# Row maxima of six pairs of attention units taken by one VectorE instruction each

## The edit

Twelve of the units, in six pairs (7 and 8, 10 and 11, 18 and 19, 22 and 23, 33 and 34, 43 and 44), no longer have a maximum instruction each. In SCHEDULE, `max2.g` stands where `max.g` stood, and `max.(g+1)` is removed. The instruction waits until the scores of both units are done, reads both slots (they are adjacent in PSUM) in one tensor_reduce with an output of 128 x 2, and signals both maxima at its end. The exponentials stay one per unit.

```diff
-max.7 rest.3 tok_product>6 max.8 store_q.2 exp.7 add_maps w_quant.1 store_parts.2 max.9 exp.8 load_raw.3 score.10 add_tokens
-load_raw.4 exp.9 score.11 load_feed.3 a_stats.4 middle.3 turn_q.1>6 load_raw.5 invert.0.0 max.10 scale_q.0.0
-load_feed.1 score.12 move_q.1 max.11 proj_q.3>7 exp.10 a_mean.4 a_eps.4 exp.11 w_max.2 a_rstd.4 score.13 take_q.3
+max2.7 rest.3 tok_product>6 store_q.2 exp.7 add_maps w_quant.1 store_parts.2 max.9 exp.8 load_raw.3 score.10 add_tokens
+load_raw.4 exp.9 score.11 load_feed.3 a_stats.4 middle.3 turn_q.1>6 load_raw.5 invert.0.0 max2.10 scale_q.0.0
+load_feed.1 score.12 move_q.1 proj_q.3>7 exp.10 a_mean.4 a_eps.4 exp.11 w_max.2 a_rstd.4 score.13 take_q.3
...
-max.18 exp.17 weigh.0.0.0>7 max.19 exp.18 score.20 w_max.3 weigh.0.0.1 high.4 score.21 max.20 store_q.4 exp.19
+max2.18 exp.17 weigh.0.0.0>7 exp.18 score.20 w_max.3 weigh.0.0.1 high.4 score.21 max.20 store_q.4 exp.19
...
-w_inverse.3 low.4 max.22 move_sums.0.0 score.24 w_abs.2 weigh.0.1.0>7 max.23 w_norm.3 exp.22 store_parts.4
+w_inverse.3 low.4 max2.22 move_sums.0.0 score.24 w_abs.2 weigh.0.1.0>7 w_norm.3 exp.22 store_parts.4
...
-score.33 w_add.3 move_q.2 invert.1.1 max.32 score.34 load_v.3 turn_w.2>6 max.33 exp.32 scale_q.1.1 max.34 exp.33
+score.33 w_add.3 move_q.2 invert.1.1 max.32 score.34 load_v.3 turn_w.2>6 max2.33 exp.32 scale_q.1.1 exp.33
...
-exp.42 score.44 max.43 weigh.1.1.4 w_abs.5 max.44 score.45 w_quant.4 turn_q.3>7 exp.43 c_mean.0 max.45 exp.44
+exp.42 score.44 max2.43 weigh.1.1.4 w_abs.5 score.45 w_quant.4 turn_q.3>7 exp.43 c_mean.0 max.45 exp.44
...
+            def score_max_pair(g):
+
+                qi, n = units[g]
+                assert units[g + 1] == (qi, n + 1) and g % SLOTS + 1 < SLOTS
+                dve.wait_ge(s_done, g + 2)
+                first = 2 * BANK * (g % SLOTS)
+                both = ps[:, first:first + 4 * BANK].rearrange("p (u c) -> p u c", u=2)[:, :, A0:A0 + T]
+                dve.tensor_reduce(negmax[:, qi % 2, n:n + 2], both, AX_X, ALU.max, negate=True).then_inc(max_done, 2)
+
...
-                 "add_tokens": add_tokens, "bias_rest": bias_rest, "bias_low": bias_low, "max": score_max, "invert": invert,
+                 "add_tokens": add_tokens, "bias_rest": bias_rest, "bias_low": bias_low, "max": score_max, "max2": score_max_pair, "invert": invert,
```

## The program it belongs to

```python
def reference(x, txt, ...):          # x (8,3,96,96), txt (8,512,256)
    h = patches(x) @ W.T + b         # 36 patch tokens, class token ahead, + positions
    h = concatenate([h, txt], 1)     # (8, 549, 256)
    # attention, 16 heads of 16 channels, over the reshaped layout
    n = layernorm(h)
    q, k, v = ((n @ Wx + bx).reshape(b, 16, 16, 549) for x in "qkv")
    attn = softmax(einsum('bhdt,bhds->bhts', k, v) * temperature, -1)
    h = h + einsum('bhdt,bhts->bhds', q, attn).reshape(b, 549, 256)
    # feed-forward with blockwise FP4 quantize and dequantize (blocks of 16)
    n = layernorm(h)
    g, y = fp4_linear(n, w_gate), fp4_linear(n, w_up)      # 704 wide
    return h + fp4_linear(silu(g) * y, w_down)
```

## Baseline

| | |
|---|---|
| Time, median of 3 | 153.97 us |
| The profiled execution's own time | 152.98 us |
| Its span on the slowest core | 151.2 us |
| PE busy | 131.1 us (87%) |
| VectorE (DVE) busy | 123.5 us (82%) |
| ScalarE (ACT) busy | 99.2 us (66%) |
| GpSimd (POOL) busy | 69.5 us (46%) |
| Row maxima, line 1308, x73 | 49.8 us, mean 717 ns |
| Row maxima of w, x and h in blocks of 16 | line 1231 |
| Exponentials, line 875, x73 | 51.9 us, mean 721 ns |

### Profiler output for the unedited kernel

One profiled execution on the slowest core, in us unless ns is written; L12 is line 12 of the kernel. 1 busy time (PEld: TensorE's weight loads), 2 busy tenths in 40 slices (PEclk: granted clock), 3 DMA queues, 4 the chain that ended last, 5 costly groups with the idle time before them and its releaser, 6 DMA issues.

```text
span 151.2 us, 2933 instructions; the slowest of 8 cores (147.3 to 151.2 us)
## 1 busy us (share of the span) xinstructions
PE 131.1 (87%) x934; PEld 75.0 (50%) x934; DVE 123.5 (82%) x247; ACT 99.2 (66%) x252; POOL 69.5 (46%) x88
## 2 busy tenths in 40 slices
PE   5994759997978986799967997999999998979991
PEld 5872535675553332343322333543665665647781
DVE  1538937989999999979999989697769999998911
ACT  0515556594989999878999899699752632552310
POOL 7996588009205359797932082042405433131200
PEclk9999965999999999559999999599999999999999
DMA  5952876799999741650011111100021000000111
GB/s 90 233 192 69 156 178 150 146 269 195 280 202 267 144 123 38 150 143 0 2 28 32 37 35 32 44 2 0 4 47 52 2 0 0 4 27 0 35 35 52
DMA packets 14069, 13.21 MB, mean 87 GB/s; under 512 B 2776, under 2 KB 12436, under 8 KB 14055
## 3 DMA queue, kind: packets, MB, share of 16 engines
q1 hardware_dynamic: 13105, 12.14, 33.6%
q10 hardware_dynamic: 950, 0.90, 3.0%
HBM read 9.72 MB, written 3.31 MB: 86 GB/s over the span
## 4 chain that ended last, share of the span: by engine, by line
PE 49%; DVE 21%; ACT 18%; issue 9%; POOL 0%; DVEq 0%; ACTq 0%; POOLq 0%
ACT probs L875 13%; PE ps L1143 11%; PE ps L1170 11%; PE ps L1129 10%; PE ps L1201 5%; DVE neg_max L1308 4%; PE ps L1011 3%; PE ps L968 3%; DVE steps_home L1253 3%; DVE scaled_home L1249 2%; DVE temp_home L457 2%; PE ps L1183 2%; PE ps L1047 1%; DVE a_normed L1227 1%; DVE temp_home L1351 1%
## 5 line engine op out<-in xcount | busy, mean ns | idle before, releaser
L875 ACT ACTIVATE probs<-ps,neg_max 128x549 f32<-128x549 f32 x73 | 51.9, 721 | 10.4 <-DVE neg_max L1308 9.5
L1308 DVE TENSOR_REDUCE neg_max<-ps 128x1 f32<-128x549 f32 x73 | 49.8, 717 | 7.2 <-PE ps L1129 7.0
L1129 PE MATMUL ps<-v_stack,k_stack 128*128 128x275 bf16 (+3 forms) x132 | 24.2, 303 | 6.8 <-ACT probs L875 6.3
L1143 PE MATMUL ps<-probs,q_scaled 128*32 128x275 f32 (+6 forms) x340 | 26.3, 407 | 0.8 <-ACT kvq L776 0.4
L1170 PE MATMUL ps<-w_gate_up_t,x_home 128*128 128x352 f32 (+2 forms) x80 | 24.1, 480 | 1.3 <-ACT x_home L776 1.3
L1129 PEld LDWEIGHTS ps<-v_stack,k_stack 128*128 128x128 bf16 (+1 forms) x132 | 8.4, 103 | 24.5 <-ACT probs L875 19.0
L1170 PEld LDWEIGHTS ps<-w_gate_up_t,x_home 128*128 128x128 f32 (+2 forms) x80 | 12.6, 179 | 9.3 <-ACT x_home L776 2.2
L1143 PEld LDWEIGHTS ps<-probs,q_scaled 128*32 128x32 f32 (+1 forms) x340 | 9.0, 112 | 13.2 <-issue 9.8
L875 ACT ACTIVATION_READ_ACCUMULATOR probs<-ps,neg_max 128x1 f32 x73 | 15.0, 205 | 0.0
L1201 PE MATMUL ps<-w_down_t,kvq_w_home 128*128 128x256 f32 (+5 forms) x72 | 12.6, 348 | 0.1
L1011 PE MATMUL ps<-kvq_w_home,a_normed_t 128*128 128x256 f32 x48 | 12.5, 397 | 0.0
(11 more groups left out here) (116 smaller groups left out, 214.0 us busy)
## 6 DMA issues: line engine op xcount, KB each, us to landing
w_raw<-w_rows_dram SPq DMA_DIRECT2D x4, 352.0 KB, 6.7
v_stack<-split_scratch SPq DMA_DIRECT2D x18, 68.6 KB, 3.8
k_stack<-split_scratch SPq DMA_DIRECT2D x18, 68.6 KB, 2.7
split_scratch<-kv_parts SPq DMA_DIRECT2D x3, 384.0 KB, 5.4
h_rows<-txt_dram SPq DMA_DIRECT2D x7, 128.0 KB, 4.7
kvq_w_home<-wkvq_dram ACTq DMA_DIRECT2D x3, 256.0 KB, 6.4
tok_w_home<-tok_wt_dram SPq DMA_DIRECT2D x2, 384.0 KB, 6.6
w_raw<-down_rows_dram SPq DMA_DIRECT2D x2, 352.0 KB, 7.4
```

The source lines that it names most:

```text
L875: act.activation(pt[:, g % PROBS, :], unit_scores(g), ACT.Exp, bias=negmax[:, qi % 2, n:n + 1], accum_out=zsum[:, qi % 2, n:n + 1]).then_i ...
L1129: mm = pe.matmul(bank(2 * slot + f, rows, o, o + s1 - s0, base), weights, columns, start=True, stop=True)
L1143: mm = pe.matmul(bank(b, 32, 0, s1 - s0, 32 * e), qs[lo:lo + k, s, c, j, :], pt[lo:lo + k, slot_of(qi, u), s0:s1], start=(c == 0), stop=(c ...
L1308: dve.tensor_reduce(negmax[:, qi % 2, n:n + 1], unit_scores(g), AX_X, ALU.max, negate=True)\
```

## Measured

Run time went up by 0.59%.

The kernel with the change takes 154.68 us, the median of 15 runs (154.12 to 157.82), against 153.97 us before; the ratio is 1.0059, with a 95% interval of 1.003 to 1.0088. A second timing of both, side by side, gave 154.68 against 153.49 us, ratio 1.008 (1.0046 to 1.0114). The change makes the kernel slower, by less than 1%.

What follows compares the result with a forecast made beforehand. The prediction took a ring of three score slots (TensorE, VectorE, ScalarE) as the bound; 0.6 + 0.5 + 0.15 less 0.1 gave 1.15 us, cut to 0.7 us for later waits: 154.7 us, range 153.7 to 155.6.

Steps and rivals of the forecast that it cites:

- the cause: First exponential of a pair can't start until both maxima are done, some 0.6 us later; worth differs by pair.
- the sum behind it: Over the six pairs: about 0.6 + 0.5 + 0.15, less perhaps 0.1 that VectorE gives back, 1.15 us.
- the part to be swallowed: Some of the 1.15 us swallowed by later waits that other work ends, so 0.7 us taken.
- What VectorE saves: On VectorE, joint maximum about 1.29 us against about 1.35 us for two: 0.06 us a pair, 0.4 us in all.
- Pairs 7 and 18: Exponential 7 waited on its maximum: plus 0.6 us; at 18 ScalarE is the chain: plus 0.5 us.
- Pair 33: Exponential 33 slips as much, but the chain lies on 2.91 us of weighing matmuls behind it: nothing.
- Pairs 10 and 43: At these first exponentials ScalarE is busy or waiting for something else: 0 to 0.15 us each.
- the split: Cost by pair: 0.6 us at 7, 0.5 at 18, nothing at 33, 0 to 0.15 each at 10, 22, 43.
- Pair 22: At its first exponential ScalarE is busy or waiting for something else: 0 to 0.15 us.

## Looking back

### Why the prediction was right about the outcome, and where it missed

The prediction was slower, 154.7 us (153.7 to 155.6), with 0.6 for slower; measured were 154.68 us and a ratio of 1.0059, in a second timing 1.008. The direction, the cause and the time hold; of the sum behind it, the terms of two pairs and the part to be swallowed do not, so the closeness of the time is partly luck.

**The main cause.** A joint maximum signals both units at its end, so ScalarE gets the first unit's maximum about 0.6 us later, and with it TensorE its slot. With twelve single maxima, of which each pair signals only at the end of its second, the kernel took 154.76 against 153.28 us (ratio 1.0116, 1.0068 to 1.0165), and the first exponentials of the pairs 7, 18 and 33 came 0.63, 0.57 and 0.56 us later by the median of the cores, as with the change (0.57, 0.50, 0.57). With the wait for both units' scores alone these steps were 0.04 us and zero, and the span averaged over the cores grew by 0.2 us, where the late signal alone gave 1.4 and the change 1.6 us.

**What VectorE saves.** Forecast was about 1.29 us for 1,098 elements, a gain of 0.06 us a pair, on an engine seldom waited for. Measured were 1.298 us against 1.36 us for two neighbours: right, and too little to matter. The Trainium skill, page "VectorE: DVE Perf Modes", section "The TRN2 errata — SBUF-src ops pay a fixed extra latency per instruction", has an operation from PSUM take 120 cycles and one for each element at 0.96 GHz, which by that page is an estimate of 1.27 us for 1,098 elements and 0.70 us for 549; the trace agrees to about 3% (1.298 and 0.718 us). By the same rule one instruction fewer should save an estimated 0.125 us; as neighbours overlap here (two take 1.36 us, not 1.44), half of that was left.

**Pairs 7 and 18**, forecast at 0.6 and 0.5 us because ScalarE had waited on maximum 7 and was itself the chain at 18: measured 0.57 and 0.50 us, and with these two pairs alone joined the kernel took 153.90 against 153.28 us (1.0055, 1.0016 to 1.0094). Right.

**Pair 33**, forecast as a late exponential that nothing waits for, since TensorE's weighing stood in the chain: exponential 33 came 0.57 us late, but on core 0 it was over at about 66.3 us, and the scores of unit 36, which it releases, began only at 68.28 us, when the weighing ended. The weighing itself was 1.47 us late, no more than exponential 32 had been (1.48 us). Right.

**Pairs 10 and 43: this is the step that failed.** They were put at 0 to 0.15 us each, as ScalarE was taken to be busy or waiting for something else. Measured were 0.64 us at 10, of which 0.33 us came back within two exponentials, and 0.61 us at 43. A pair pays (how much later its maximum begins, as it waits for the second unit's scores) + (how much later it is released) - (slack of its first exponential), and never less than nothing. The later release is 0.58 us: an exponential can begin 1.34 us after a joint maximum began, and 0.76 us after a single one.

At 10 the slack was nothing. ScalarE was busy, but it came free just as maximum 10 was done; exponential 10 began 0.76 us after it. So the late release showed in full. With the pairs 10, 22, 33 and 43 joined and 7 and 18 left single, the joint maximum began 0.06 us later and exponential 10 came 0.64 us late. In the change pair 7 had made the slot for unit 11's scores free late as well; VectorE waited 0.65 us for them, and pair 10's delay came on top of pair 7's. With the late signal alone there is no such wait, and the two delays overlapped: exponential 10 was 0.68 us late against exponential 6, of which 0.63 us were there at exponential 7 already.

At 43 the slack was real, 0.42 us, but too small for the release, and the wait was left out: the joint maximum began 0.44 us later, and 0.44 + 0.58 - 0.42 = 0.60 us, against 0.61 measured. The late signal alone left 0.21 us there, the wait alone nothing. Joined without 7 and 18, the pairs 10, 22, 33 and 43 gave 1.0047 (1.0012 to 1.0081), not the near nothing that the split said.

**Pair 22**, put at 0 to 0.15 us too, was measured at 0.04 us in the change and at 0.29 us when it alone was joined (time 153.89 against 153.49 us, ratio 1.0035, 1.0002 to 1.0068; mean span of the cores 149.57 against 149.73 us). By the same rule 0.18 + 0.58 - 0.48 = 0.28 us are due when it is alone. In the change the exponentials before it are late already, which gives it more slack: with 7 and 18 alone joined, exponential 22 made up 0.12 us on exponential 19.

**What was swallowed.** Of a sum of 1.15 us the prediction took 0.7 us. The steps on the chain came to twice that sum: 0.57 + 0.50 us at 7 and 18, 0.31 us kept at 10, 0.61 us at 43, and 0.38 us between the exponentials 48 and 50, where every core of the change had half clock and seven of the eight took 0.2 to 0.5 us longer. By exponential 60 the change ran 2.2 us behind (median of the cores). The average core ended 1.6 us later over all executions, the time of the slowest rose by about 0.9 to 1.2 us. That the forecast met the time is therefore partly luck, two errors that cancel: terms left out of the sum, and too little given back. On core 0 the half-clock stretches gave back a large part. The matmuls behind pair 33 began 1.47 us late and took 2.56 instead of 2.91 us, because more of them fell behind the end of a stretch at 0.50 of full clock, near 68 us in both traces. And from exponential 67 to 68 the lag fell from 2.16 to 0.90 us, as four matmuls that had taken 2.40 us at half clock took 1.36 us at full clock; the kernel before had a half-clock stretch there on two of its eight cores, the change on none of the cores 0 to 6.

**Two variants that should have cost nothing.** The joint wait alone and pair 22 alone timed at 1.005 and 1.0035, intervals just above 1, while their average core was within 0.2 us of before. Their slowest cores were longer (151.88 and 151.82 us against about 151.2). The traces place most of this. Set beside core 0 of the kernel before, which had half clock at the same places (near 20, 61 and 95 us), core 0 with the joint wait alone lost 0.09 us up to exponential 42, 0.30 us behind pair 43 and 0.20 us more at exponential 68, and core 3 with pair 22 alone kept nearly all of the 0.29 us of its step. Over all executions it is these cores that suffer: at a mean clock of 0.944 cores took 0.8 and 0.5 us longer than cores of the kernel before at this clock, at 0.988 only 0.0 and 0.1 us. A further 0.2 to 0.4 us were there in both traces at exponential 6, ahead of every pair; why, the runs do not show.

### What to carry to other kernels

Joining two steps of a pipelined ring saves one instruction's overhead (0.06 us here) and costs the first consumer the length that the second half adds (0.58 us here, 1.30 against 0.72) plus the wait for the second input. Before joining, compare that sum, both parts of it, with the time by which the first consumer was late anyway; where it waited on this very result, as at pair 7, all of it is lost. That the consumer was busy is not slack: at pair 10 ScalarE was busy until the very moment at which its maximum was ready. If units are to be joined at all, take those whose consumer begins later than its input is ready by more than that sum, and expect a joint wait to pass on the delay of an earlier pair.

### What the runs showed of the hardware

The clock moved the span of a core more than the change did. Cores of one and the same kernel before, at work of the same shape, took 147.6 to 148.2 us at a mean granted clock of 0.988 and 151.2 to 152.1 us at 0.944. With the change, 37 to 40% of the cores' executions had a mean clock below 0.95, before 15 to 17%; with the pairs 7 and 18 alone joined, 1%. On core 0 the kernel before had low clock (0.60) from 96 to 99 us and none from 76 to 84; after the change it was the other way round (the rows are first before, then after):

```profile
80.00:84.00 4.00, 3.29 (x29) 0.97 (x27) 3.92 (x10) 4.00 (x13) 0.76 (x3) 1.00 0.13 27
...
96.00:99.00 3.00, 3.00 (x12) 1.61 (x11) 1.70 (x4) 1.33 (x4) 0.29 (x1) 0.60 0.15 44
```

```profile
80.00:84.00 4.00, 3.90 (x18) 1.93 (x18) 3.78 (x10) 3.59 (x11) 0.76 (x3) 0.50 0.25 45
...
96.00:99.00 3.00, 2.71 (x16) 1.36 (x16) 2.91 (x6) 2.95 (x10) 0.79 (x2) 1.00 0.17 36
```

These stretches lay elsewhere when the work had moved by a microsecond or two, but they also differ from core to core within one execution; that the delay is what moved them is not shown. For differences under 1% of a kernel on eight cores, the time of the slowest core is therefore a blunt measure, and steps counted between like instructions on all cores tell more.
